# Attention heads: another order of pieces, row maxima and closings within a head's thirteen units

### Which function is being tuned?

```python
def _attn(q, k, v, causal):
    scale = 1.0 / math.sqrt(q.shape[-1])
    s = jnp.einsum('bhqd,bhkd->bhqk', q, k) * scale
    if causal:
        ...
        s = jnp.where(mask, s, jnp.finfo(s.dtype).min)
    return jnp.einsum('bhqk,bhkd->bhqd', jax.nn.softmax(s, axis=-1), v)
...
a1 = _attn(q, k1, v1, causal=True)     # "lat": keys from the latent, 32 + 64 wide, v 32 wide
a2 = _attn(q, ks, vs, causal=False)    # "sel": 64 selected keys
a3 = _attn(q, kw, vw, causal=True)     # "win": keys from x
out = g[:, 0] * a1 + g[:, 1] * a2 + g[:, 2] * a3
```

### Which lines change?

It changes the tables that say which unit does what, with the waits that follow from them. The pieces of the next head move from units 0, 1, 3, 6, 7, 9 to 0, 1, 3, 4, 5, 6. The row maxima, which stood in units 5 to 8 and 10 to 12 of the head before and in unit 0 of their own head (three to five in each), stand in units 2 to 12 of the head before, one to three in each. The closings move from units 4, 5, 8 to 7, 8, 9, the transposed maxima of the first half from unit 11 to 10. The copied sums `sA` get two banks in place of one. The number of operations is the same.

```diff
--- before.py
+++ after.py
@@ -739,18 +739,19 @@
         same = [x for x in range(CH) if places[x] == places[c]]
         return (0, max(x for x in same if x < c)) if c > same[0] else (-1, same[-1])
 
-    PV_LAG = 3
+    PV_AT = {(w + 3) % UNITS: [((w + 3) // UNITS, w)] for w in range(UNITS)}
     OWN_AT = 8
 
 
-    USES = {0: ("q", 0), 1: ("win", 0), 2: ("max", 1), 3: ("lat", 0), 4: ("pair", 1), 5: ("sel", 0), 6: ("q", 1),
-            7: ("win", 1), 8: ("pair", 0), 9: ("lat", 1), 11: ("max", 0)}
+    USES = {0: ("q", 0), 1: ("win", 0), 2: ("max", 1), 3: ("lat", 0), 4: ("q", 1), 5: ("win", 1), 6: ("lat", 1),
+            7: ("pair", 1), 8: ("sel", 0), 9: ("pair", 0), 10: ("max", 0)}
+    AT = {use: u for u, use in USES.items()}
     AHEAD = {("max", 1): 0, ("pair", 1): -1, ("sel", 0): -1, ("pair", 0): 0}
     PIECES = [use for use in USES.values() if use[0] in ("q", "win", "lat")]
     BY_ACT = [use for use in USES.values() if use[0] in ("q", "win", "lat", "max")]
     BY_DVE = [use for use in USES.values() if use[0] != "lat"]
     NP, NU, NA, ND = len(PIECES), len(USES), len(BY_ACT), len(BY_DVE)
-    COPY_A = {2: (-1, 1), HALF0 + PV_LAG: (0, 0)}
+    COPY_A = {2: (-1, 1), 7: (0, 0)}
     COPY_B = 3
 
 
@@ -758,8 +759,8 @@
     MAX0 = len(MAXES)
     MAXES += [(4, 2, 0)] + [(qi, kind, part) for kind in range(2) for qi in range(4, TQ) for part in range(2)]
     NM = len(MAXES)
-    MAX_AT = {5: (0, 3, 1), 6: (3, 5, 1), 7: (5, 7, 1), 8: (7, 9, 1), 10: (9, 13, 1), 11: (13, 17, 1), 12: (17, 21, 1),
-              0: (21, 26, 0)}
+    MAX_AT = {2: (0, 1), 3: (1, 3), 4: (3, 5), 5: (5, 7), 6: (7, 10), 7: (10, 13), 8: (13, 16), 9: (16, 19),
+              10: (19, 22), 11: (22, 24), 12: (24, 26)}
     NEEDS = {0: 1, 1: 2, 5: 3, MAX0: 4, MAX0 + 1: 5, MAX0 + 9: 6}
 
     with ExitStack() as ctx:
@@ -784,7 +785,7 @@
         prob = [sb(f"prob{j}", [P, BANK]) for j in range(SLOTS)]
         w_winv, w_dv = prob[0:KD], prob[KD][0:KL, :]
         top = [sb(f"row_max{j}", [P, TQ, 3, 2]) for j in range(2)]
-        sA, sB = sb("pair_rows", [P, BANK]), sb("sel_rows", [P, BANK])
+        sA, sB = [sb(f"pair_rows{j}", [P, BANK]) for j in range(2)], sb("sel_rows", [P, BANK])
         mixes = sb("mixes", [P, 2, 4, 2])
         share = sb("share", [P, 4, 2])
         part = sb("o_part", [P, 4, 2, VH])
@@ -824,7 +825,7 @@
             for hd in range(2):
                 for u in range(UNITS):
                     unit(NH // 2 - 1, hd, u)
-            for u in range(6):
+            for u in range(AT["sel", 0] + 1):
                 unit(NH // 2 - 1, 2, u)
 
         def use_index(u):
@@ -858,7 +859,7 @@
                         sp.dma_start(kT[par][kind][0][MROW, :], k.max_rows[kind, :, 0:T]).then_inc(ind_in, 16)
 
 
-                last_piece = use_index(9) + 1
+                last_piece = use_index(AT["lat", 1]) + 1
                 with sp.Fori(0, NH // 2 - 1) as i:
                     for par in range(2):
                         sp.wait_ge(use_mm, (2 * i + par) * NU + last_piece)
@@ -917,14 +918,14 @@
                         ahead, half = COPY_A[u]
                         head = head_of(i, hd, ahead)
                         wait_alone(act, pv_done, head * UNITS + (HALF0, SEL)[half], passed)
-                        if not (isinstance(i, int) and head == 0 and half == 0):
-                            wait_alone(act, use_mm, (period - 1 + (1 - half)) * NU + use_index((4, 8)[half]) + 1, passed)
-                        act.copy(sA[:], ps_a[:]).then_inc(a_copied, 1)
+                        if not (isinstance(i, int) and head == 0):
+                            wait_alone(act, use_mm, (period - 1) * NU + use_index(AT["pair", half]) + 1, passed)
+                        act.copy(sA[half][:], ps_a[:]).then_inc(a_copied, 1)
                     if u == COPY_B and there(i, hd, -1):
                         head = head_of(i, hd, -1)
                         wait_alone(act, pv_done, (head + 1) * UNITS, passed)
                         if not (isinstance(i, int) and head == 0):
-                            wait_alone(act, use_mm, (period - 1) * NU + use_index(5) + 1, passed)
+                            wait_alone(act, use_mm, (period - 1) * NU + use_index(AT["sel", 0]) + 1, passed)
                         act.copy(sB[:], ps_b[:]).then_inc(b_copied, 1)
                     if there(i, hd):
                         head = head_of(i, hd, 0)
@@ -1004,12 +1005,12 @@
                                         ).then_inc(fin_step, 1)
 
                 def unit(i, hd, u):
-                    maxes = list(range(*MAX_AT[u][0:2])) if u in MAX_AT and there(i, hd, MAX_AT[u][2]) else []
+                    maxes = list(range(*MAX_AT[u])) if u in MAX_AT and there(i, hd, 1) else []
                     for j in maxes[:2]:
-                        reduce_max(i, hd, u, j)
+                        reduce_max(i, hd, j)
                     evacuate(i, hd, u)
                     for j in maxes[2:]:
-                        reduce_max(i, hd, u, j)
+                        reduce_max(i, hd, j)
 
                 def evacuate(i, hd, u):
                     use = USES.get(u)
@@ -1043,9 +1044,8 @@
                                                    in1=qT[par][0][MROW, cols], op0=ALU.mult, op1=ALU.subtract
                                                    ).then_inc(dve_read, 1)
 
-                def reduce_max(i, hd, u, j):
-                    ahead = MAX_AT[u][2]
-                    head, par = head_of(i, hd, ahead), (hd + ahead) % 2
+                def reduce_max(i, hd, j):
+                    head, par = head_of(i, hd, 1), (hd + 1) % 2
                     qi, kind, span = MAXES[j]
                     bank = ps_m[j % 2]
                     wait_alone(v, max_mm, head * NM + j + 1, passed)
@@ -1120,7 +1120,7 @@
                             mm = pe.matmul(ps_q[MROW, t * P:(t + 1) * P], top[par][:, 4 * half + t, :, 0], k.eye[:],
                                            start=True, stop=True)
                     else:
-                        src = sA if kind == "pair" else sB
+                        src = sA[half] if kind == "pair" else sB
                         if kind == "pair":
                             wait_alone(pe, a_copied, 2 * head + half + 1, passed)
                         else:
@@ -1134,11 +1134,11 @@
                     half, kb, skip, n = keys_of(u)
                     c, kind = chunks_of(u)[which]
                     if u == 0 and which == 0:
-                        wait_alone(pe, act_read, head * NA + act_uses_before(11) + 1, passed)
-                        wait_alone(pe, dve_read, head * ND + dve_uses_before(11) + 1, passed)
+                        wait_alone(pe, act_read, head * NA + act_uses_before(AT["max", 0]) + 1, passed)
+                        wait_alone(pe, dve_read, head * ND + dve_uses_before(AT["max", 0]) + 1, passed)
                     if u == HALF0 and which == 0:
-                        wait_alone(pe, act_read, (head + 1) * NA + act_uses_before(2) + 1, passed)
-                        wait_alone(pe, dve_read, (head + 1) * ND + dve_uses_before(2) + 1, passed)
+                        wait_alone(pe, act_read, (head + 1) * NA + act_uses_before(AT["max", 1]) + 1, passed)
+                        wait_alone(pe, dve_read, (head + 1) * ND + dve_uses_before(AT["max", 1]) + 1, passed)
                     back, c0 = before_on(c, BANK_OF)
                     if there(i, hd, back):
                         wait_alone(pe, exp_done, (head + back) * CH + c0 + 1, passed)
@@ -1157,9 +1157,8 @@
                             pe.matmul(out[:, 0:P], big, future_k, start=False, stop=False)
                     mm.then_inc(score_mm, 1)
 
-                def row_maxima(i, hd, u, j):
-                    ahead = MAX_AT[u][2]
-                    head, par = head_of(i, hd, ahead), (hd + ahead) % 2
+                def row_maxima(i, hd, j):
+                    head, par = head_of(i, hd, 1), (hd + 1) % 2
                     qi, kind, part = MAXES[j]
                     if j in NEEDS:
                         wait_alone(pe, made, head * NP + NEEDS[j], passed)
@@ -1205,21 +1204,19 @@
                     mm.then_inc(pv_done, 1)
 
                 def unit(i, hd, u):
-                    maxes = list(range(*MAX_AT[u][0:2])) if u in MAX_AT and there(i, hd, MAX_AT[u][2]) else []
+                    maxes = list(range(*MAX_AT[u])) if u in MAX_AT and there(i, hd, 1) else []
                     for which in range(2):
                         if there(i, hd):
                             scores(i, hd, u, which)
                         if which < len(maxes):
-                            row_maxima(i, hd, u, maxes[which])
+                            row_maxima(i, hd, maxes[which])
                     if u in USES:
                         use_bank(i, hd, u)
-                    if len(maxes) > 2:
-                        row_maxima(i, hd, u, maxes[2])
```

(10 more changed lines are left out.)

### Where does the old version spend its time?

One profiled execution on the slowest core, in us unless ns is written; L12 is line 12 of the kernel. 1 busy time (PEld: TensorE's weight loads), 2 busy tenths in 40 slices (PEclk: granted clock), 3 DMA queues, 4 the chain that ended last, 5 costly groups with the idle time before them and its releaser, 6 DMA issues. The chain is left out here.

```text
span 4901.8 us, 189947 instructions
## 1 busy us (share of the span) xinstructions
PE 4311.6 (88%) x75384; PEld 2987.7 (61%) x75384; DVE 3130.3 (64%) x17296; ACT 1903.9 (39%) x6735; POOL 638.4 (13%) x715
## 2 busy tenths in 40 slices
PE   8965889898879898876999999999999999997668
PEld 5622333333323333335889889888989888987346
DVE  5645555555245555544888788878878878886341
ACT  4411333333323334342444444444444444443121
POOL 0000333333033333323000000000000000000002
PEclk9986899999989999995555555555555555555769
DMA  2100000000000000010000000000000000000024
GB/s 70 35 28 7 4 4 4 3 4 2 21 3 5 2 3 2 2 46 2 4 4 4 5 4 4 4 5 4 4 5 4 4 5 4 4 4 3 14 93 114
DMA packets 52909, 66.91 MB, mean 14 GB/s; under 512 B 22185, under 2 KB 44721, under 8 KB 52110
## 3 DMA queue, kind: packets, MB, share of 16 engines
q1 hardware_dynamic: 47706, 51.51, 3.3%
q0 software_dynamic: 3072, 4.26, 0.5%
q10 hardware_dynamic: 1332, 0.02, 0.0%
HBM read 49.42 MB, written 6.36 MB: 11 GB/s over the span
## 5 line engine op out<-in xcount | busy, mean ns | idle before, releaser
L938 ACT ACTIVATE prob<-ps_s 128x512 f32<-128x512 f32 (+4 forms) x832 | 408.0, 499 | 635.7 <-PE ps_s L1154 617.8
L1616 PEld LDWEIGHTS ps_lstm<-hp,wh 128*128 128x128 f16 x12276 | 414.7, 106 | 265.1 <-DVE hp L1855 237.7
L1616 PE MATMUL ps_lstm<-hp,wh 128*128 128x2 f16 x12276 | 491.5, 167 | 92.2 <-DVE hp L1855 29.8
L1616 PE MATMUL ps_sru<-hp,wr 128*128 128x2 f16 x12276 | 469.6, 165 | 32.6 <-DVE hp L1876 32.6
L1710 ACT ACTIVATE gates<-pre 128x12 f32<-128x12 f32 x1024 | 219.2, 214 | 717.7 <-DVE pre L1754 717.7
L1622 PE MATMUL ps_sru<-hp,wr 128*128 128x4 f16 x12276 | 470.0, 166 | 3.9 <-DVE hp L1827 3.9
L1622 PE MATMUL ps_lstm<-hp,wh 128*128 128x4 f16 x12276 | 469.9, 166 | 0.0
L1616 PEld LDWEIGHTS ps_sru<-hp,wr 128*128 128x128 f16 x12276 | 406.5, 104 | 36.4 <-DVE hp L1876 36.4
L1622 PEld LDWEIGHTS ps_sru<-hp,wr 128*128 128x128 f16 x12276 | 406.5, 104 | 4.4 <-DVE hp L1827 4.4
L1622 PEld LDWEIGHTS ps_lstm<-hp,wh 128*128 128x128 f16 x12276 | 406.5, 104 | 0.0
L895 POOL TENSOR_TENSOR raw<-raw,rot 64x512 f32<-64x512 f32 x128 | 161.4, 1261 | 1466.2 <-DVE rot L1036 1455.5
(11 more groups left out here) (450 smaller groups left out, 10469.0 us busy)
## 6 DMA issues: line engine op xcount, KB each, us to landing
ex_w<-in_fc_dram SPq DMA_DIRECT2D x16, 1024.0 KB
moe_w<-in_ew_dram SPq DMA_DIRECT2D x8, 1024.0 KB, 6.0
wk<-in_w_wink_dram SPq DMA_DIRECT2D x32, 96.0 KB, 2.0
rows_scratch<-rows SPq DMA_DIRECT2D x1, 2112.0 KB, 7.8
xT<-in_xT_dram SPq DMA_DIRECT2D x2, 1024.0 KB, 9.1
moe_w<-in_sw_dram SPq DMA_DIRECT2D x2, 1024.0 KB, 9.4
x_res<-in_xT_dram SPq DMA_DIRECT2D x2, 1024.0 KB, 6.4
out_dram<-base_rows SPq DMA_DIRECT2D x1, 2048.0 KB, 7.5
```

Of the source, the lines that this page charges most:

```text
L938: act.activation(prob[SLOT_OF[c]][0:rows, 0:n], ps_s[BANK_OF[c]][0:rows, 0:n], ACT.Exp, scale=SCALE / QK_SCALE ** 2).then_inc(exp_done, 1)
L1616: pe.matmul(ps[:, s, 1, place[c], :], w2[:, q, c * P:(c + 1) * P], hp[:, q, 0, :], start=False, stop=False, skip_group_check=True)
```

### How fast was the old version?

| | |
|---|---|
| time before, median of 3 runs | 4914.04 us (4897.02 to 4916.25) |
| profiled execution | 4903.55 us, span 4901.8 us |
| PE, DVE, ACT, POOL busy over the span | 4311.6, 3130.3, 1903.9, 638.4 us |
| PE, DVE, ACT, POOL busy in 1500 to 1800 us (heads of the second batch element) | 266.38, 170.12, 118.10, 101.54 us |
| granted TensorE clock in 1500 to 1800 us | 0.98 |

### Did it help?

Slower: a run takes 1.6% more time than it did.

The changed kernel takes 4985.84 us (4980.7 to 4990.92, 4 runs) against 4913.12 us before (4897.02 to 4916.25, 4 runs): a ratio of 1.0155, 95% interval 1.013 to 1.0179. It is 73 us slower; 31 were forecast. In the traces the stretch from the start of the heads' first q piece to that of the last grew by the same 73 us, from 1620.5 us (479.3 to 2099.8) to 1693.9 us (477.7 to 2171.6), so the whole loss lies there.

The account below looks back on a forecast made before the run. The prediction took TensorE to set the pace, busy 266 of 300 us. Idle time of about 5.8 us a head, 1.0 us more, times 31 steady heads gave +31 us: 4945 us, range 4890 to 4985.

Parts of the forecast that it names:

- TensorE paces this stretch, and no work was removed.: In the heads' stretch TensorE sets the pace, busy 266 of 300 us at clock 0.98; no operation is removed.
- From a q piece through the window piece behind it (VectorE's three steps, then GpSimd's three) a chain costs 10.3 us, and the spread maxima make TensorE wait for it.: Two q-then-window chains a head cost 10.3 us each; TensorE idles 3.4 us at unit 3's maximum, 1.9 at unit 7's.
- Idle time rises from 4.8 to 5.8 us a head.: TensorE's idle time a head: 3.4 us in first chain, 1.9 in second, 0.5 of the rest; 1.0 us more.
- "Times 31 steady heads that is +31 us": Idle time of 1.0 us more a head over 31 steady heads gives +31 us; the head's lead-in may add a few.
- The closings' move and the second copied bank free no wait.: Later closings (units 7 to 9) and two banks for `sA` free no wait the profile rows show; no size given.
- The way to the other side, that TensorE's work would hide the chains (about 4870 us).: TensorE's work between pieces hides more of chains, maxima's 2 us a head return: about 4870 us; faster by over 0.5% 0.17.

### Why the time was slower than forecast

The forecast was 4945 us, 31 us more than before, all of it waiting. Measured were 4985.8 us, 73 us more. The waiting came as forecast; the rest, 44 us by difference and 47 by the clock's own sum, is TensorE at a granted clock of 1.2 in place of 2.4 GHz, most of it behind its idle gaps.

**TensorE paces this stretch, and no work was removed.** Right: the count of matmuls is the same, and TensorE's stretch of heads grew by 73 us, the whole loss.

**From a q piece through the window piece behind it (VectorE's three steps, then GpSimd's three) a chain costs 10.3 us, and the spread maxima make TensorE wait for it.** Right, and close: 10.4 and 10.5 us pass between the end of a q piece and the product that needs the window piece. (The rows of the kernel before give 2.5 + 1.9 + 5.8 = 10.2 us; the sum took 5.9 for the last term.) TensorE's waits for GpSimd went from nothing to 40.5 us in 600 us, while its waits of row-maximum products for VectorE's maxima (L1058) went from 26.0 to 4.2 us.

**Idle time rises from 4.8 to 5.8 us a head.** Right in sum: 5.8 us were measured. That the sum came out so exactly is partly luck, since its parts were off: 2.5 us in units 1 to 3 (3.4 forecast), 1.55 in unit 7 (1.9), about 1.7 elsewhere (0.5).

**"Times 31 steady heads that is +31 us", and that was the whole sum.** Wrong, and the step that failed. It takes the matmuls' own time as fixed and puts the clock at nothing. In the changed kernel they run more often at half clock: 158 us against 65 us before, added up from slices of 1 us over 1400 us of the heads, which costs 47 us. With some 29 us of waiting (0.95 us x 31) that makes 76 us, and 73 were measured. The main cause of the loss is therefore that TensorE now pauses for GpSimd in places behind which its clock falls: gaps of 1.2 and 0.8 us in units 2 and 3 and of 1.5 us in unit 7. The clock's share is shown by a run: with matmuls that compute nothing of use put into those three gaps, and the chains left as long as they were, the ratio to the kernel before fell from 1.0155 to 1.0053, 50 us, and the time at half clock to 58 us. Filled one group at a time the gaps gave back 31 us (units 2 and 3) and 20 us (unit 7); the time at half clock fell by 49 and 70 us, worth 25 and 35. A second run shows it from the other side: with the maxima from unit 7 on moved one unit later, TensorE waits about as long as before the change (5.1 against 4.8 us a head), but the time at half clock stays at 167 us, and the kernel takes 4945.4 us, 45 more than the one before.

**The closings' move and the second copied bank free no wait.** Nothing measured speaks against it: with the row maxima alone put back into their old places, and the earlier pieces kept too, the kernel took 4918.6 us, 0.34% more than before. The cause of that rest stays open. But the room that the earlier pieces make can be used. With the maxima one unit later than in the change, so that each piece is made when its product comes, the kernel took 4869.6 us, 0.73% less than before, with no wait for GpSimd and 34 us at half clock. Whether the closings' move has a part in that was not tested.

**The way to the other side, that TensorE's work would hide the chains (about 4870 us).** It did not, as the 40.5 us of waits for GpSimd show; to hide them the products had to stand a unit later.

### What carries over to other kernels?

When operations move within a loop that TensorE paces, add up each chain that a moved operation ends (here VectorE's three steps, then GpSimd's three, 10.3 us) and compare it with the TensorE work between its ends; an operation spread out evenly can still stand a unit too early. Then count a gap of 1 to 2 us on TensorE twice: once as waiting, once as the half clock that can follow it. Read the second from windows of 1 us, since mean clocks over hundreds of us (0.99 before against 0.95 after, from 1450 to 2100 us) look harmless. Matmuls that compute nothing of use, put into the gap, tell the two apart. As a remedy, moving the consumer was better here (4869.6 against 4922.4 us): it removed the waits for GpSimd and left 34 us at half clock.

### What did the runs show of the hardware?

In the changed kernel a gap of 1.55 us in unit 7, ending at 1563.11, was followed by about 3.5 us at half clock, and a close group of gaps of 0.59, 1.17 and 0.91 us, ending at 1597.15, by about ten. With matmuls that compute nothing of use in these gaps, the time at half clock in 1400 us of the heads fell from 158 to 58 us.

The size of a gap alone does not settle it. Three heads later the changed kernel has the same gap of 1.55 us in unit 7, and the clock stays up. Its timeline, then its windows (window, length, TensorE busy, granted clock, DMA share, GB/s):

```profile
1721.90 0.38 PE L1176 MATMUL ps_m<-k_win_hi,qT_hi 96*128 96x512 f16 x1 [1.55 <-POOL k_win_lo L901]
```

```profile
1722.00:1724.00 2.00, 2.00 (x17) 1.00 0.00 0
1724.00:1728.00 4.00, 3.96 (x31) 1.00 0.00 0
```

The kernel before has gaps of about 1.9 and 1.1 to 1.3 us, close together, head after head. In this one, of 1.92 and 1.27 us (its timeline, then its windows), the clock stays up too:

```profile
1604.56 0.38 PE L1177 MATMUL ps_m<-k_lat_hi,qT_hi 96*128 96x512 f16 x1 [1.92 <-DVE row_max L1058]
```

```profile
1602.00:1604.00 2.00, 0.65 (x9) 1.00 0.00 0
1604.00:1606.00 2.00, 1.44 (x10) 1.00 0.00 0
...
1608.00:1610.00 2.00, 1.04 (x16) 1.00 0.00 0
1610.00:1612.00 2.00, 1.69 (x16) 1.00 0.00 0
```

Two heads earlier it was at 0.51 from 1504 to 1511 us, behind the same pair's first gap. In the first batch element the kernel before lost its clock once in nearly every head (twelve stretches between 575 and 1173 us, 48 us), in the second only four times (17 us), with the same program. What decides between them is not shown here.
